# Four instead of three fields looked up by one-hot matmuls, from the second tile on, with the title's products as row tiles

### What does this kernel compute?

```python
idx = Xi[:, :, 0]                                     # B 2048 rows, F 26 fields, V 12500, E 32
fm_first_order = first_tables[f_idx, idx] * Xv
emb = second_tables[f_idx, idx] * Xv[:, :, None]
sum_emb = jnp.sum(emb, axis=1)
fm_second_order = 0.5 * (sum_emb * sum_emb - jnp.sum(emb * emb, axis=1))
title_emb = jnp.sum(title_table[title_feature] * title_value[:, :, None], axis=1)   # 20 words of 6250
video_emb = video_feature @ video_W.T + video_b
deep_emb = jnp.concatenate([emb.reshape(B, F * E), title_emb, video_emb], axis=1)
x = jax.nn.relu(deep_emb @ W1 + b1)                   # 896 -> 512
x = jax.nn.relu(x @ W2 + b2)                          # 512 -> 256
total = fm_first_order.sum(1) + fm_second_order.sum(1) + x.sum(1) + bias[0]
```

### What was edited?

OWN goes from 3 to 4 and FIRST from 3 to 1: four fields come by one-hot matmuls, from the second tile on, so there are 26 gathers in the first tile, 22 in the following and 23 in the last: 357. The four tables are split into high part and rest in 28 pieces of one 462-column block, 14 ahead of the first tile and 14 in it, through five buffers (three of them lie in tiles that are free until then). In the title, the two rows of a group stand on partitions 0 to 59 and 64 to 123, and each has a matmul of its own with 49 columns; the second one-hot is 50 wide, not 98. The one-hots of the title have two buffers, not four. The diff, cut:

```diff
-OWN = 3
+OWN = 4
 G = F - OWN
...
-Q = PARTS * GI * L
+
+RT = P // GI
+QK = PARTS * L
+Q = P
 GROUPS = P // GI
-W = GI * HI
+W = HI + HI % 2
...
-FIRST = 3
+FIRST = 1
...
-PJ = 2
-PIECES = [(k, j, min(j + PJ, JS)) for k in range(OWN) for j in range(0, JS, PJ)]
-
-SLOTS = 2
-FIRST_PIECES = 2
-PER_TILE = (len(PIECES) - FIRST_PIECES) // 2
+PIECES = [(k, j) for k in range(OWN) for j in range(JS)]
+
+SLOTS = 5
 A_STAGES = [range(0, 3), range(3, JS)]
+EARLY_OWN = 2
+RING = 2
...
-        lo_hot = [sb(f"lo_hot{i}", [Q, GC, P], bf16) for i in range(CHUNKS)]
-        hi_part = [sb(f"hi_part{i}", [Q, GC, W], bf16) for i in range(CHUNKS)]
+        lo_hot = [sb(f"lo_hot{i}", [Q, GC, P], bf16) for i in range(RING)]
+        hi_part = [sb(f"hi_part{i}", [Q, GC, W], bf16) for i in range(RING)]
...
+        piece = [sb(f"piece{i}", [P, CW])[:] for i in range(2)]
+        piece += [xt[1][:].rearrange("p k n -> p (k n)")[:, 0:CW], h1[1][:].rearrange("p m n -> p (m n)")[:, 0:CW],
+                  scaled[1][:, 0:CW]]
...
+                nc.vector.scalar_tensor_tensor(picked[:], cand_of[:].unsqueeze(2).to_broadcast([P, CAND, EA]),
+                                               ocand[s][:, k:k + 1],
+                                               pcand.rearrange("p (c e) -> p c e", e=EA), ALU.is_equal,
...
-            one_hots(0, range(CHUNKS))
+            one_hots(0, [0, 1])
             dve.wait_ge(index_loaded, 16)
             other_slots()
+            own_rows()
             prepare(1, 1)
-            own_rows()
-            subtract_high(0)
+            one_hots(0, [2, 3])
+            for n in range(JS):
+                subtract_high(n)
             words(1, 1, 1)
-            subtract_high(1)
-            one_hots(1, range(AHEAD))
-            dve.wait_ge(values_loaded, 16)
-            nc.vector.tensor_copy(fvalue_p, fvalue[:, 0, :]).then_inc(value_moved, 1)
+            one_hots(1, [0])
             dve.wait_ge(own_constants_loaded, 32)
             nc.vector.tensor_copy(q_of_p, q_of[:]).then_inc(constants_moved, 1)
             dve.wait_ge(constants_moved, 1)
-            for t in range(2):
-                fields(0, t, prepared=True)
-                own_pieces = range(FIRST_PIECES + t * PER_TILE, FIRST_PIECES + (t + 1) * PER_TILE)
+            dve.wait_ge(q_loaded[1], 16)
+            own_one_hots(1, 1, 0)
+            for n in range(JS, EARLY_OWN * JS):
+                subtract_high(n)
+            one_hots(1, [1])
+            own_one_hots(1, 1, 1)
+            dve.wait_ge(values_loaded, 16)
+            nc.vector.tensor_copy(fvalue_p, fvalue[:, 0, :]).then_inc(value_moved, 1)
+
+            def tile(u, s):
+                t = 2 * u + s
+                splits = OWN - EARLY_OWN if isinstance(t, int) and t == 0 else 0
+
+                fields(u, s, prepared=True)
                 one_hots(t + 1, [2])
-                for n in own_pieces[:2]:
+                look_up(t + 1, 1 - s, 0)
+                for n in range(EARLY_OWN * JS, (EARLY_OWN + splits) * JS):
                     subtract_high(n)
+                own_one_hots(t + 1, 1 - s, 2)
                 one_hots(t + 1, [3])
-                for n in own_pieces[2:4]:
-                    subtract_high(n)
-                words(t + 2, t, 2)
+                words(t + 2, s, u + 2)
+                look_up(t + 1, 1 - s, 1)
+                if OWN > 3:
+                    own_one_hots(t + 1, 1 - s, 3)
                 one_hots(t + 2, [0])
-                for n in own_pieces[4:]:
-                    subtract_high(n)
-                if t + 2 == FIRST:
-                    dve.wait_ge(q_loaded[1], 16)
-                    own_one_hots(FIRST, 1, 0)
+                look_up(t + 1, 1 - s, 2)
+                dve.wait_ge(q_loaded[s], 16 * (u + 1 + s))
+                own_one_hots(t + 2, s, 0)
                 one_hots(t + 2, [1])
-                if t + 2 == FIRST:
-                    own_one_hots(FIRST, 1, 1)
+                if OWN > 3:
+                    look_up(t + 1, 1 - s, 3)
+                own_one_hots(t + 2, s, 1)
...
-                    last = nc.tensor.matmul(pw[:, g // GB, g % GB * W:(g % GB + 1) * W], lo_hot[c][:, g, :],
-                                            hi_part[c][:, g, :], start=True, stop=True)
+                    half, n = g // (2 * GB), g % (2 * GB)
+                    for i in range(GI):
+                        words_of = slice(i * RT, i * RT + QK)
+                        last = nc.tensor.matmul(pw[:, 2 * half + i, n * HI:(n + 1) * HI], lo_hot[c % RING][words_of, g, :],
+                                                hi_part[c % RING][words_of, g, 0:HI], start=True, stop=True)
...
                 if js[0] == 0:
                     pe.wait_ge(q_hot_ready[k], t - FIRST + 1)
+                    if isinstance(t, int) and t == FIRST:
+                        pe.wait_ge(rest_ready, (k + 1) * JS)
...
+                if own and not (before_last and OWN == 3):
+                    candidates(t + 1, 1 - s, 2, range(JS))
...
-                if own and not before_last:
-                    candidates(t + 1, 1 - s, 2, range(JS))
+                if own and not before_last and OWN > 3:
+                    candidates(t + 1, 1 - s, 3, range(JS))
...
-                    n = GB * GI
-                    first_item = (c * GC + half * 2 * GB) * GI
+                        act.wait_ge(hots_used, t * CHUNKS + c + 1 + RING)
+                    n = 2 * GB
+                    first_item = (c * GC + half * n) * GI
                     nc.scalar.activation(
-                        weight[:, :, first_item:first_item + 2 * n].rearrange("p h (b i) -> p b h i", i=n),
-                        pw[:, 2 * half:2 * half + 2, 0:GB * W].rearrange("p b (i h) -> p b h i", h=HI),
+                        weight[:, :, first_item:first_item + n * GI].rearrange("p h (n i) -> p i h n", i=GI),
+                        pw[:, 2 * half:2 * half + 2, 0:n * HI].rearrange("p i (n h) -> p i h n", h=HI),
...
-                if isinstance(t, int) and t < 2:
-                    for n in range(FIRST_PIECES + t * PER_TILE, FIRST_PIECES + (t + 1) * PER_TILE):
+                if isinstance(t, int) and t == 0:
+                    for n in range(EARLY_OWN * JS, (EARLY_OWN + 1) * JS):
                         high_part(n)
...
                 weights(t + 1, 2)
+                if isinstance(t, int) and t == 0:
+                    for n in range((EARLY_OWN + 1) * JS, OWN * JS):
+                        high_part(n)
...
-            high_part(0)
             for c in range(CHUNKS):
-                if c == 2:
-                    high_part(1)
+                high_part(c)
                 weights(0, c)
+            for n in range(CHUNKS, JS):
+                high_part(n)
...
+        a = np.asarray(a)
+        rows = np.zeros((GI, RT, TILES, GROUPS), a.dtype)
+        rows[:, :QK] = np.concatenate([a.reshape(TILES, GROUPS, GI, L).transpose(2, 3, 0, 1)] * PARTS, axis=1)
+        return rows.reshape(P, TILES, GROUPS)
```

More of the change, by code:

```diff
@@ L94, in build @@
         scaled = [sb(f"scaled{s}", [P, F * E]) for s in range(2)]
-        scaled_early = scaled[1]
+        scaled_early = scaled[0]
         findex = sb("findex", [P, TILES, F], i32)
@@ L109, in build @@
         tvalue = [sb(f"tvalue{s}", [Q, GROUPS]) for s in range(2)]
-        wconst = sb("wconst", [Q, 1 + PARTS - 1])
+        wconst = sb("wconst", [Q, PARTS - 1])
         count16 = sb("count16", [Q, P], i16)
@@ L139, in build @@
         ocand = [sb(f"ocand{s}", [P, OWN], i32) for s in range(2)]
-        cand_of = sb("cand_of", [P, CW])
-        picked = sb("picked", [P, CW])
+        cand_of = sb("cand_of", [P, CAND])
+        picked = sb("picked", [P, CAND, EA])
         NR = TILES * OWN
[L145 to L148, removed]
+        early_rows = rows[1][:].rearrange("p f e -> p (f e)")
+        own_row = early_rows[0:NR, 0:P].bitcast(i32)
+        own_neg = early_rows[0:NR, P:2 * P]
+        own_w = early_rows[0:NR, 2 * P:3 * P].bitcast(i32)
+        own_m = early_rows[0:NR, 3 * P:4 * P].bitcast(i32)
         own_q = sb("own_q", [NR, P], f16)
@@ L157, in build @@
         w1_sb = sb("w1_sb", [P, KB, H1])
-        piece = [sb(f"piece{i}", [P, PJ, CW]) for i in range(SLOTS)]
         w2_sb = sb("w2_sb", [P, KH, H2])
@@ L296, in load_piece @@
             def load_piece(n):
-                k, a, b = PIECES[n]
-                sp.dma_start(piece[n % SLOTS][:, 0:b - a, :],
-                             own_table[:, k, a:b, :]).then_inc(piece_loaded[n % SLOTS], 16)
+                k, j = PIECES[n]
+                sp.dma_start(piece[n % SLOTS], own_table[:, k, j, :]).then_inc(piece_loaded[n % SLOTS], 16)
             sp.dma_start(ttable[:], title_table).then_inc(title_loaded, 16)
@@ L332, in _ @@
             sp.wait_ge(q_written, 16)
-            load_q(FIRST, 1)
-            load_q(FIRST + 1, 0)
+            load_q(FIRST, FIRST % 2)
+            load_q(FIRST + 1, 1 - FIRST % 2)
             for n in range(SLOTS, len(PIECES)):
@@ L338, in _ @@
```

(79 more changed lines are left out.)

### Where does the old version spend its time?

One profiled execution on the slowest core, in us unless ns is written; L12 is line 12 of the kernel. 1 busy time (PEld: TensorE's weight loads), 2 busy tenths in 40 slices (PEclk: granted clock), 3 DMA queues, 4 the chain that ended last, 5 costly groups with the idle time before them and its releaser, 6 DMA issues.

```text
span 489.1 us, 11572 instructions
## 1 busy us (share of the span) xinstructions
PE 404.6 (83%) x4492; PEld 366.6 (75%) x4492; DVE 393.8 (81%) x668; ACT 192.7 (39%) x419; POOL 361.8 (74%) x382
## 2 busy tenths in 40 slices
PE   0676568759979896998969899896989969897997
PEld 0366558649879795987869698795979869796986
DVE  6988819929879897998978799897889979897822
ACT  0843534433333533333353333435334333533243
POOL 5777777777777777777777777777777777777772
PEclk9765796788999999899989989998999989999799
DMA  5952423211112121111112111121211112111110
GB/s 183 318 120 59 115 47 93 38 14 27 15 15 28 14 27 14 26 15 13 27 14 27 13 21 19 14 27 13 26 14 22 19 13 23 14 14 15 14 15 6
DMA packets 24177, 18.97 MB, mean 39 GB/s; under 512 B 12686, under 2 KB 21854, under 8 KB 24030
## 3 DMA queue, kind: packets, MB, share of 16 engines
q0 software_dynamic: 12096, 6.41, 12.3%
q1 hardware_dynamic: 11918, 12.29, 8.8%
q10 hardware_dynamic: 144, 0.01, 0.0%
HBM read 18.66 MB, written 0.02 MB: 38 GB/s over the span
## 4 chain that ended last, share of the span: by engine, by line
POOL 73%; issue 24%; PE 1%; DMA 1%; POOLq 0%; DVE 0%; ACT 0%
POOL rows L360 73%; DMA rows<-in_table,fslot 1%; DMA findex<-in_field_index 0%; PE pw L714 0%; POOLq L84 0%; PE pt L789 0%; POOLq L369 0%; PE pf L789 0%; PE pt L795 0%; ACT h L928 0%; PE pt L707 0%; DVE scaled L560 0%; POOLq L372 0%; DVE fslot L389 0%; DVE fslot L393 0%
## 5 line engine op out<-in xcount | busy, mean ns | idle before, releaser
L360 POOL DMA_INDIRECT rows<-in_table,fslot x378 | 361.6, 957 | 118.2 <-issue 114.9
L833 ACT ACTIVATE weight<-pw 128x784 f32<-128x784 f32 x128 | 98.7, 827 | 29.7 <-PE pw L663 29.4
L694 PE MATMUL pf<-own_high,q_hot 128*128 128x462 f32 x266 | 108.7, 408 | 0.0
L743 PEld LDWEIGHTS pt<-xt,w_sb 128*128 128x128 f32 x840 | 104.0, 205 | 3.7 <-ACT xt L870 2.8
L743 PE MATMUL pt<-xt,w_sb 128*128 128x128 f32 x840 | 103.6, 287 | 1.9 <-ACT xt L870 1.9
L695 PE MATMUL pf<-own_rest,q_hot 128*128 128x462 f32 x266 | 104.2, 392 | 0.0
L471 DVE TENSOR_TENSOR lo_hot<-lo,beside 120x2048 bf16<-120x2048 bf16 x64 | 77.7, 1214 | 0.0
L663 PE MATMUL pw<-hi_part,lo_hot 120*128 120x98 bf16 x1024 | 61.2, 215 | 16.1 <-ACT weight L833 11.3
L663 PEld LDWEIGHTS pw<-hi_part,lo_hot 120*128 120x128 bf16 x1024 | 52.5, 102 | 28.2 <-issue 25.6
L469 DVE TENSOR_TENSOR hi_part<-key,beside 120x1568 bf16<-120x1568 bf16 x64 | 61.7, 964 | 1.7
L474 DVE TENSOR_TENSOR hi_part<-hi_part,beside 120x1568 bf16<-120x1568 bf16 x64 | 61.7, 964 | 0.0
(11 more groups left out here) (108 smaller groups left out, 315.9 us busy)
## 6 DMA issues: line engine op xcount, KB each, us to landing
rows<-in_table,fslot POOLq DMA_INDIRECT x378, 2.4
piece<-in_own_table SPq DMA_DIRECT2D x9, 462.0 KB
w_sb<-in_w SPq DMA_DIRECT2D x1, 1536.0 KB, 11.2
q_row<-q_rows SPq DMA_DIRECT2D x13, 96.0 KB, 3.0
weight<-in_video_t SPq DMA_DIRECT2D x1, 1024.0 KB, 4.7
ttable<-in_title_table SPq DMA_DIRECT2D x1, 784.0 KB, 5.9
piece<-in_own_table SPq DMA_DIRECT2D x3, 231.0 KB
w_sb<-in_w SPq DMA_DIRECT2D x1, 512.0 KB, 9.9
```

The source lines that it names most:

```text
L360: pool.indirect_dma_start(out=rows[s][:, f, :], out_offset=None, in_=table, in_offset=bass.IndirectOffsetOnAxis(ap=fslot[s][:, f:f + 1], a ...
L694: nc.tensor.matmul(pcand, hot[:, j, :], own_high[k][:, j, :], start=(j == 0), stop=False)
L743: last = nc.tensor.matmul(ph1[:, m, :], w1_sb[:, k, m * P:(m + 1) * P], xt[s][:, k, :], start=(k == 0), stop=(k == KB - 1))
L833: nc.scalar.activation(weight[:, :, first_item:first_item + 2 * n].rearrange("p h (b i) -> p b h i", i=n), pw[:, 2 * half:2 * half + 2, 0: ...
```

### How fast was the old version?

| what | value |
|---|---|
| time, median of 3 (lowest, highest) | 490.02 us (489.2, 490.23) |
| the profiled execution's own time; its span | 490.87 us; 489.1 us |
| TensorE matmul busy | 404.6 us (83%) |
| VectorE busy | 393.8 us (81%) |
| GpSimd busy | 361.8 us (74%), 378 gathers |
| ScalarE busy | 192.7 us (39%) |
| chain that ended last | GpSimd 73%, issue 24% |
| mean granted TensorE clock | 0.916 |

### What was expected?

The prediction took TensorE to become the limit: first rows at 43 us, a first tile of 35, 13 tiles of 28.3, one of 25.5 and 10 of tail make 481 us. It forecast 482 us, 80% between 466 and 503.

### Did it help?

New time over old: 1.0185, so slower.

The changed kernel takes 499.58 us (498.6 to 500.39), the kernel before 489.97 us beside it: a ratio of 1.0185 with a 95% interval of 1.0161 to 1.021. It is slower by 9.6 us; the spans of the two profiled executions, 498.0 and 489.1 us, differ by 8.9 us.

A forecast was written before the change was run, and what follows sets the result against it.

The forecast's parts named there:

- the start: Ahead of and in the first tile: 14 subtractions of half of 1.0 us before it, 14 more in it.
- The steady pace: Steady tiles: TensorE becomes the limit, at 27.5 to 29.3 us a tile, likely 28.3.
- that sum: TensorE's steady tile: about 25.0 us of work, 3.1 us for the fourth field, 0 to 1 us more for the title.
- TensorE's work before: Steady tile before the change: TensorE works about 25.0 us and idles 3.7 us waiting for gathered rows.
- the title's products: TensorE, title: 32 half-column matmuls on two row tiles take 0.75 to 1.0 us a chunk, against 0.74 us for 16.
- the way to the slower side: Title's products: doubled weight loads make a chunk 1.5 us, a tile 31 us, the kernel about 512 us; slower overall 0.32.
- the first tile's rows: End of the stretch ahead of the first tile: rows at 43 us, against 36 taken for before.
- the fifteenth tile and the tail: End of the kernel: one tile of 25.5 us with three fields, then 10 us of tail.

### Why the prediction had the pace right and the direction wrong

**The main cause: the tables' split at the start, with nothing later to absorb it.** The four tables' 28 pieces, blocks of 462 columns, are loaded, copied to a high part and subtracted ahead of the first tile and in it. With only the first table loaded and split, and the steady tiles as they are, the kernel took 480.7 us instead of 499.6, 2% less than the kernel before. The 21 pieces thus cost 19 us: they put the second tile's rows at 91.4 us instead of 71.1. Before, pieces went through too, but VectorE idled 3.9, 10.7 and 9.3 us ahead of the first three tiles, waiting for gathers: these, not the pieces, set when the tiles began.

**The lateness stays because TensorE has no idle time.** With three fields and all else of the change, the first rows came just as late, at 51.7 us, and the second tile, with seven pieces fewer ahead of it, still 8.2 us later than before the change; yet the kernel took 482.4 us: TensorE needed 25.2 us a tile, and from the fifth tile on the tiles waited for gathers again, which had not been held up. With four fields it needs 28.3 us in every tile, more than 22 gathers at 1.25 us, 27.5 us, so it never catches up. Cutting the fourth field from 14 matmuls to 4 brought the tile to 26.1 us and the kernel to 470.3 us.

**The steady pace was forecast right.** The prediction said that TensorE would become the limit at 28.3 us a tile; it is 28.3 us. Two terms of that sum were off and cancelled, which was luck. TensorE's work before was taken as 25.0 us from one tile with a wait of 3.7 us; the mean wait is 2.9 us, 20.0 us in seven tiles, so the work was 25.8 us. And the title's products were priced at 0.75 to 1.0 us a chunk, with 1.5 us as the way to the slower side (about 516 us by its own sum, where it says 512); most chunks take 0.51 us, the longest 0.69, less than the 0.74 us before. The slower side came about, but not in that way.

**The step that failed was the start.** The prediction put the first tile's rows at 43 us and that tile at 35 us; they measured 51.4 and 40.0 us. It took the first rows to stand at 36 us before the change; the trace has them at 38.7, and this misreading makes 2.7 of the 8.4 us by which they came later than forecast. It also gave 35.5 us to the fifteenth tile and the tail, which took 38.6 us, and 37.4 already before the change. The three misses make 16.5 us: 481 us became 498 us, and a gain of 8 us a loss of 9. It priced the pieces by the length of their subtractions, 0.5 us each, and they took 0.55 us from start to start; it left out the way that a piece takes. A piece is loaded, copied by ScalarE and subtracted by VectorE before its buffer takes the next. SyncE issued nothing from 21.2 to 28.8 us while the row numbers went to DRAM, and VectorE stood idle for 7.85 us, up to 35.15 us, until the next piece had landed and been copied. With pieces issued ahead of that wait the first rows came 4.75 us earlier and the kernel took 493.9 us. In the first tile the subtractions stand ahead of the title's one-hots in VectorE's order, so TensorE idled 7.9 us for them and went on at the lower of its two clock levels (a granted clock of 0.50 from 75 to 83 us; in the mean 0.76 from 51.4 to 91.4 us, 1.00 after). With only the first table split, and no piece left in the first tile, that tile took 26.0 us at a mean granted clock of 0.99.

The wait itself can't simply go: the Trainium skill, DMA: Bandwidth & Descriptors, section "Two DMAs through the same engine are not ordered", says that a DMA which reads what an earlier one wrote must wait for the earlier one's completion. No run here tried it without; moving the wait behind five loads of pieces was enough to win 5.7 us.

Not told apart by a run: how much of the remaining 15 us of the late start is ScalarE's copies, VectorE's subtractions, or the time that a piece takes to land. The trace gives shares for the first tile alone, where the pieces cost 14.0 us: VectorE's 14 subtractions take 7.7 us there (0.55 us each from start to start), it idles 4.8 us more ahead of them, waiting for ScalarE's copies, and ScalarE in turn waits 4.9 us for pieces to land.

### What carries over to other kernels?

When a change moves a tuned kernel from one limit to another, price the start by itself: count each piece's whole round (load, copy, subtract, buffer free again) and what stands behind it in each engine's order, not the engine time of one step. A late start costs nothing while the engine that sets the pace later can still catch up, and its full length once that engine has no idle time; so look at the idle time that the change uses up. An extra field of 14 matmuls at 0.21 us buys off one gather of 1.25 us only while TensorE idles anyway.

### What did the runs show of the hardware that was not expected?

- Two products of 60 rows and 49 columns, on two groups of rows, cost less than one of 120 rows and 98 columns: 32 took 0.51 us in most chunks, 16 ns each (0.69 in the longest), and 16 had taken 0.74 us, 46 ns each. The Trainium skill, TensorE: Matmul & The Clock Gate, section "The mechanism", says that a weight load overlaps with matmuls in flight only when their row groups differ. The trace before does not bear out the "only": a full-row weight load is recorded at 238.46 us, between the starts of two full-row matmuls at 238.38 and 238.67 us. No run here parts the loads from the halved columns.
- TensorE's granted clock averaged 0.97 from 200 to 400 us before, with an idle stretch in each tile, and 1.00 after, without one.
- VectorE's pick of a candidate costs the same with the candidate numbers broadcast over 33 columns as with a full row of them: 691 against 692 ns.
